# A mixture-of-experts layer: waits and order of work at the end of the first phase

### Which function is being tuned?

```python
x = layernorm(x + attn(x))                     # attn: Bu = u B^T, scan with a circulant W, y = hs C^T + D*u
probs = softmax(flat @ router_w + router_b)    # 8 experts, top 2 kept
sh = gelu(flat @ sw1 + sb1)                    # shared expert, hidden width 256
shared_out = sh @ sw2 + sb2
h1 = gelu(einsum('td,edh->teh', flat, rw1) + rb1)
expert_out = einsum('teh,ehd->ted', h1, rw2) + rb2
out = layernorm(x + shared_out + einsum('ted,te->td', expert_out, weights))
```

### Which lines change?

In the first phase's list of each engine:

- The first layer of the shared expert for v = 21, which writes another bank than v = 20, waits for 20 gelus and no longer for 21.
- From step 16 on, ScalarE computes the routing's exponents (every odd step) behind the second gelu of the step, no longer ahead of it.
- The last two products of the block table's first part (`words(0)`) go from the end of step 18 to the middle of step 19.
- The turned weights (`w9T`) go to the bank of the turned rows, and not to the bank of logits and ranks; the waits that guard the two banks change accordingly.

```diff
-        ps_w9T = ps_misc[0:PT * M9, PT * E + (PT + 1) * NB:PT * E + (PT + 1) * NB + P]
+        ps_w9T = ps_x1T[0:PT * M9, 0:P]
...
                 reused(pe, x1T_sb, g)
+                reused(pe, w9T_sb, (g + 2 - LAG) // 2 + 1)
...
                 else:
-                    reused(pe, w9T_sb, g // 2)
+                    reused(pe, rank_sb, g // 2)
...
             def turned_weights(j):
                 pe.wait_ge(w9_sb, j + 1)
-                pe.wait_ge(rank_sb, j + 1)
+                pe.wait_ge(x1T_sb, min(2 * j + LAG - 2, NG))
...
-                if v >= 2 * (NG - LAG) + 2:
+                if v >= 2 * (NG - LAG) + 1:
                     pe.wait_ge(sh_sb, v - 1)
                 else:
                     reused(pe, sh_sb, v)
...
                     shared_first(2 * s + 1)
+                    if s == 2 * FIRST + 1:
+                        words(0)
                     shared_second(2 * s)
...
-                    if s == 2 * FIRST:
-                        words(0)
...
                 if s is not None:
                     shared_hidden(2 * s)
-                if i % 2 and group(i, 5) is not None:
+                if i % 2 and group(i, 5) is not None and i < NG:
                     exponents((i - 5) // 2)
...
                     shared_hidden(2 * s + 1)
+                if i % 2 and group(i, 5) is not None and i >= NG:
+                    exponents((i - 5) // 2)
```

### Where does the old version spend its time?

The page is one execution under the profiler, slowest core; times in us unless marked ns, Lnnn a source line. Parts: engine busy times, 40 slices in busy tenths (PEclk is TensorE's granted clock), DMA queues, the critical chain, the costliest instruction groups (busy, mean ns, idle before and its releaser), DMA issues.

```text
span 374.2 us, 9639 instructions
## 1 busy us (share of the span) xinstructions
PE 334.8 (89%) x2568; PEld 300.5 (80%) x2568; DVE 255.6 (68%) x998; ACT 194.5 (52%) x548; POOL 213.9 (57%) x235
## 2 busy tenths in 40 slices
PE   5899799999999999898799999999988899999910
PEld 3568678888888989787689999999877799999800
DVE  5988986989898999665556766566533236666640
ACT  2125366556464646564346777777544456556500
POOL 2011146576767676755564788787677702767780
PEclk9999999999999999999999999999999999999965
DMA  5949985121221111112789999996545546554110
GB/s 146 301 128 314 323 240 187 56 93 56 85 84 60 62 60 62 60 62 74 211 254 287 299 305 301 286 288 173 162 139 168 165 123 153 177 172 127 37 36 7
DMA packets 47366, 59.14 MB, mean 158 GB/s; under 512 B 6042, under 2 KB 35188, under 8 KB 47316
## 3 DMA queue, kind: packets, MB, share of 16 engines
q1 hardware_dynamic: 40532, 41.53, 38.5%
q0 software_dynamic: 6416, 16.88, 12.8%
q10 hardware_dynamic: 368, 0.13, 0.1%
HBM read 36.95 MB, written 21.56 MB: 156 GB/s over the span
## 4 chain that ended last, share of the span: by engine, by line
PE 62%; DVE 14%; issue 8%; POOL 5%; DVEq 4%; ACT 4%; DMA 1%; POOLq 0%; ACTq 0%
PE bank L681 13%; PE bank L657 12%; PE bank L571 7%; PE bank L558 5%; PE bank L572 3%; PE bank L503 3%; PE bank L488 3%; PE bank L504 3%; PE bank L489 3%; PE bank L528 3%; DVEq L349 2%; POOL rstdb L769 2%; POOL out_dram L773 2%; DVE pay L1333 2%; PE bank L515 1%
## 5 line engine op out<-in xcount | busy, mean ns | idle before, releaser
L882 ACT ACTIVATE hid<-bank,wb 128x128 f32<-128x128 f32 x312 | 89.0, 368 | 47.7 <-PE bank L657 44.0
L657 PE MATMUL bank<-x1T,wb 128*128 128x128 f32 (+1 forms) x624 | 83.9, 277 | 4.7 <-issue 4.3
L681 PE MATMUL bank<-w2all,hid 128*128 x624 | 85.2, 279 | 1.9 <-DVE pay L1333 0.8
L753 POOL DMA_INDIRECT slot_rows<-pay,sidx x64 | 67.8, 1059 | 32.1 <-issue 16.2
L657 PEld LDWEIGHTS bank<-x1T,wb 128*128 128x128 f32 x624 | 75.8, 192 | 7.5 <-issue 7.5
L681 PEld LDWEIGHTS bank<-w2all,hid 128*128 128x128 f32 x624 | 75.8, 192 | 5.9 <-issue 5.3
L773 POOL DMA_INDIRECT out_dram<-pay x64 | 63.5, 992 | 19.3 <-issue 13.0
L1327 DVE SCALAR_TENSOR_TENSOR pay<-bank,pay 128x128 f32<-128x128 f32 (+1 forms) x78 | 27.2, 348 | 42.6 <-PE bank L681 41.0
L744 POOL TENSOR_TENSOR rstd<-ve,half 128x4 f32<-128x4 f32 x16 | 17.6, 1098 | 62.3 <-DVE nm L999 62.3
L571 PE MATMUL bank<-s,hsb 128*128 128x128 f32 x256 | 41.1, 283 | 2.9 <-ACT hsb L835 2.3
L1333 DVE SCALAR_TENSOR_TENSOR pay<-bank,pay 128x128 f32<-128x128 f32 (+1 forms) x78 | 26.5, 339 | 19.5 <-issue 14.4
(11 more groups left out here) (200 smaller groups left out, 550.5 us busy)
## 6 DMA issues: line engine op xcount, KB each, us to landing
wb<-pair_weights SPq DMA_DIRECT2D x64, 258.0 KB
pay<-slot_rows SPq DMA_DIRECT2D x37, 136.0 KB
xg<-in_L_attn_u_dram SPq DMA_DIRECT2D x16, 256.0 KB, 4.0
wb<-expert_weights SPq DMA_DIRECT2D x28, 129.0 KB
pair_weights<-wall SPq DMA_DIRECT2D x2, 903.0 KB, 8.7
pair_weights<-wall SPq DMA_DIRECT2D x2, 774.0 KB, 10.4
pair_weights<-wall SPq DMA_DIRECT2D x2, 645.0 KB, 9.0
pair_weights<-wall SPq DMA_DIRECT2D x2, 516.0 KB, 7.8
```

Source lines behind the costliest of these rows:

```text
L657: last = mm(ps_h[v][k][:, b * P:(b + 1) * P], wb[m % DW][:, k, b * P:(b + 1) * P], columns[k], start=True, stop=True)
L681: last = mm(ps_y[v][:, k * P:(k + 1) * P], hid[v][:, k, b, :], w, start=b == 0, stop=b == HB - 1)
L753: pool.indirect_dma_start(rows_d, bass.IndirectOffsetOnAxis(ap=sidx[:, t:t + 1], axis=0), row(t).bitcast(I32), None).then_inc(scattered if ...
L882: last = act.activation(hid[v][:, k, b, :], ps_h[v][k][:, b * P:(b + 1) * P], ACT.Gelu, bias=wb[m % DW][:, k, HID + b:HID + b + 1])
```

### How long did it take before?

| | |
|---|---|
| time, median of 3 | 376.06 us |
| the profiled execution | 376.03 us, span 374.2 us |
| TensorE (PE) busy | 334.8 us, 89% |
| VectorE (DVE) busy | 255.6 us, 68% |
| GpSimd (POOL) busy | 213.9 us, 57% |
| ScalarE (ACT) busy | 194.5 us, 52% |
| first matmul of the second phase's turning (L644) | 192.61 us |
| granted TensorE clock, mean | 0.98 |

### What was expected?

TensorE was taken as nearly always busy late in the first phase and binding the second. Of about 4.7 us of waits attacked, most would be lost again, leaving 0.2 to 1.4, likeliest 0.6: 375.5 us, range 374.4 to 376.4.

### What happened to the run time?

Change in run time: -0.53%.

The changed kernel takes 374.42 us (median of five, 373.67 to 374.73) against 376.24 us for the kernel before beside it: a ratio of 0.9947, 95% interval 0.9932 to 0.9961, so faster by 1.8 us. The forecast was 375.5 us, 0.6 us faster, with a range down to 374.4 us, so the measured time lies at its very end. The profiled execution took 374.42 us.

What follows compares the result with a forecast made beforehand.

Steps and rivals of the forecast that it cites:

- the one on step 20: First phase, step 20: gelu table reloaded again; if issued only at its input, 1.28 of 1.4 us go; thought likelier.
- the lead with which TensorE enters step 19: End of step 18: dropping the 0.8 us block table wait turns step 17's loss into a gain of 0.4 us.
- Through step 19: Step 19: TensorE's 1.6 us wait shrinks only until the bins let the ranks through; then TensorE is 1.4 us ahead.
- Step 16: Step 16: the 1.6 us first-layer wait cannot pass on; GpSimd times the next normalisation; turned weights also await an x1T copy.
- Step 17: Step 17: TensorE gains 0.8 us, but the 1.28 us reload behind a copy starts the next gelu 0.3 to 0.5 later.
- The way to a slower end: Both gelu table reloads fully exposed and exponents reaching the weights later: 377.0 us; slower given chance 0.11.
- The second phase: Second phase, bound by TensorE: what is left reaches the end, 0.2 to 1.4 us, likeliest 0.6.

### Why was the prediction too small?

The main cause: in step 19 of the first phase ScalarE used to load the exponential's table, compute it and load the gelu table back between two gelus while TensorE waited 1.57 us, and in step 18 TensorE stood 0.78 us for the block comparison. The change takes both away. The stretch from the turned weights of step 14 to the second phase falls from 57.94 to 55.54 us, by 2.40 us. With the exponents of steps 17 and 19 put back alone it was 0.89 us longer than with the whole change, with the table's products put back alone 0.95 us longer. The two bank changes alone make 0.32 us of the 2.40.

The forecast held a time within 0.2% of the kernel before (chance 0.47) a little likelier than a faster one (0.42); the measured ratio, 0.9932 to 0.9961, leaves the first out.

The step that failed is the one on step 20. The forecast had TensorE 1.4 us ahead after step 19, and said that if the reload of the gelu table is issued only when the gelu's input is there, 1.28 us of that go, and held this likelier than a load in ScalarE's idle time. None of it went: TensorE was 2.18 us ahead before step 20 and 2.40 us at the second phase. The load ran 0.02 us after the exponential, at 177.83, and had ended 1.66 us before the gelu could start. The number for its price was right: with a small copy ahead of that gelu, which waits for the gelu's input and so holds the load back, the stretch grew by 1.43 us, the load's 1.28 us and the copy. The condition was wrong. The Trainium skill, on the page "ScalarE: Activation LUTs" under "What ACT_TABLE_LOAD costs", gives about 1283 ns for the load and adds a drain of about 1380 ns for each switch. The trace agrees on the load (1.28 us) and not on the drain: the load starts 0.02 us after the exponential's end, and in the kernel before, where the input was there, the gelu began 0.02 us after the load.

A second miss, of size, is the lead with which TensorE enters step 19: the forecast put it at 0.4 us, it was 1.22 us. It was 0.8 us less the 0.4 us that step 17 was to lose. Step 17 lost nothing (below), and leaving out the wait for the comparison together with the products behind it gave 1.13 us. Through step 19 the forecast added 1.0 us, and 0.96 us came: the second layer at the end of step 19 started 2.18 us earlier, not 1.4. The bins did limit it, as was said: the ranks waited 0.64 us for them.

Step 16: the forecast said that the 1.6 us cannot pass on, because GpSimd sets when the next normalisation begins. That was right: it begins 23.30 us after the turned weights of step 14 before and 23.31 us with the change. The two bank changes alone left 0.20 us of the 1.6, and a time of 376.1 against 376.11 us. The turned weights did come to wait for the x1T copy, 1.03 us.

Step 17: right that the gain would not last, wrong that it turns into a loss. The forecast was a gain of 0.8 us for TensorE, given back with 0.3 to 0.5 us more because the reload stands behind the x1T copy. The second layer of v = 23 came 1.11 us earlier (30.15 to 29.04 us from step 14), the copy as well, and the gelu of step 18 began 0.09 us earlier, not later (33.38 to 33.29). With the exponents of step 17 alone put back, the stretch was 55.53 us, the same as with the whole change: that move is worth nothing.

The way to a slower end that the forecast named, exponents that reach the weights later, did not come about: last in the list of step 19, they still ran 0.45 us earlier (42.55 to 42.10 us from step 14), since both gelus ahead of them had moved up. It is real, though: with the table's products put back, step 19 started later, VectorE waited 1.41 us for the exponents, and TensorE then waited 0.8 us for the running bin counts that VectorE makes.

The second phase was said to be bound by TensorE and to keep what is left. It kept it: 181.6 us before and after, and 181.3 to 181.8 us in the other five traces.

The sum has no term for the clock. In the profiled execution of the changed kernel TensorE ran at half clock from about 46.5 to 50 us, ahead of all reordered work; it was 0.77 us late at step 14, 0.58 us of it since the fall. Of the five timed runs those at 373.67 and 374.03 us have a mean granted clock of 0.982 and the other three, 374.42 to 374.73 us, 0.974 or 0.975. Later runs of the kernel before at 0.98 took 375.85 to 376 us, so that at the higher clock the gain comes out near 2.1 us, an estimate from runs of different sessions, between the measured 1.8 us and the 2.4 us of the stretch. The same fall came in the traces of four of the five other variants, and neither in the fifth, with the exponents of both steps put back, nor in that of the kernel before, whose other runs range from 0.973 to 0.98. What brings it, and whether the change has any part in it, is not settled.

### What carries over to other kernels?

Read a table load's cost from what stands ahead of it in ScalarE's own list: behind a waiting copy it is exposed, right behind the exponential it can be free if the next gelu's input is late. An operation that needs another table is best placed behind the last one of its step that a busy engine waits for, as long as its own reader can wait: here the move was worth 0.89 us in step 19 and nothing in step 17, and with a later start of step 19 the exponents came too late for VectorE. And a wait that goes away early in a pipeline is worth only what the next engine's timing lets through (of 1.6 us in step 16, 0.20 us were left a step later): follow it two steps before counting it.

### What did the runs show of the hardware?

The load of the gelu table did not wait for the input of the gelu that it serves: at 177.83 us it began 2.9 us ahead of its gelu. Held behind a copy of one column that waits for that input, it began 0.01 us after the copy (180.76 us) and the phase took 1.43 us longer. The granted TensorE clock fell to 0.50, 1.2 GHz, near 47 us in five of the seven traces and stayed at 1.00, 2.4 GHz, in two, with the work in the same order and the same wait of 2.0 us up to there; in the profiled execution of the changed kernel TensorE lost 0.58 us from there to step 14.
